# The sorting stage of a four-layer graph network: another form of the node sums, another placing of the elementwise work, another pacing of the passes

### Which function is being tuned?

```python
def _layernorm(x, axis=-1, eps=1e-05):
    m = jnp.mean(x, axis=axis, keepdims=True)
    v = jnp.var(x, axis=axis, keepdims=True)
    return (x - m) / jnp.sqrt(v + eps)
...
        def _forward(h, W, c, edge_index):
            N = h.shape[0]
            f = h + EPS
            f = f * CLIP / jnp.maximum(CLIP, _norm(f))
            fn = _norm(f)
            p = jnp.tanh(fn) * f / fn
...
            Mp = p @ W
            pn = _norm(p)
...
    x = _layernorm(x + _L0_gnn_ref(x, L0_gnn_W, L0_gnn_c, edge_index), axis=-1)
    x = _layernorm(x + _L1_gnn_ref(x, src, dst, L1_gnn_W1_1, L1_gnn_W2_1, L1_gnn_W1_2, L1_gnn_W2_2), axis=-1)
    x = _layernorm(x + _L2_gnn_ref(x, edge_index, L2_gnn_W, L2_gnn_att_src, L2_gnn_att_dst, L2_gnn_bias), axis=-1)
    x = _layernorm(x + _L3_gnn_ref(x, edge_index, edge_attr_16, batch0, L3_gnn_W, L3_gnn_a), axis=-1)
```

### What was edited?

The row sums of a pass are taken by three matmuls with `stat` as weights and 512 moving columns, copied out of PSUM by ScalarE, and brought back to the nodes by four transposes of 10 rows. SP loads x a second time, straight into the tile that is stored to T0, paced by the step; GpSimd keeps only the node numbers and the scatters. Of the 98 normalisations VectorE does 21 and ScalarE 77. In the first order passes lie on two steps of five, behind it on every even step; the halves of `factors` become 56 and 42 passes.

```diff
-    pass_steps = [n for n in range(STEPS) if n % 3 != 2 and n + 1 not in turns][:CH]
+    pass_steps = [n for n in range(STEPS) if (n % 5 in (0, 2) if n < LENGTH else n % 2 == 0)][:CH]
...
-        return pass_steps[BATCH * b + BATCH - 1] + 5
+        return pass_steps[BATCH * b + BATCH - 1] + 9
...
+    def norm_step(m):
+        if m < SOONER:
+            return max(batch_step(m // BATCH) + 2, 32 + 3 * m)
+        return LENGTH + 2 + 2 * (m - SOONER)
+
+    def by_vector(m):
+        return m >= SOONER and m % 3 == 2
...
+    def filed_in(n):
+        return [m for m in range(CH) if 4 * m // 3 == n]
...
-                def file_x(m):
-                    sp.wait_ge(file_made.sem, file_made.after(m, "rows"))
-                    sp.wait_ge(file_made.sem, file_made.after(m, "node"))
-                    sp.dma_start(chunk_rows(g.T0, m, W0), flat(filed[:, m % 2, :, :])).then_inc(filed_x[m % 2], 16)
+                def file_in(m):
+                    h = m % 2
+                    sp.wait_ge(file_cleared, 1)
+                    if m >= 2:
+                        sp.wait_ge(filed_x[h], m // 2 * 16)
+                    rows = filed[:, h, :, 0:D]
+                    if m < CH - 1:
+                        sp.dma_start(rows, node_rows(x, m)).then_inc(file_loaded[h], 16)
...
-                    file_made.done(gp.tensor_copy(filed[:, m % 2, :, 0:D], xin[:, m % 4, :, :]), "rows")
-                    file_made.done(gp.tensor_scalar(filed[:, m % 2, :, W0 - 1], node_f[:, :], float(m * NODES), None, ALU.add), "node")
-
-                def norm_rows(m):
-                    h = m % 4
-                    gp.wait_ge(scaled.sem, scaled.after(m // BATCH, "offset"))
-                    gp.wait_ge(xr_loaded[h], rows_in(m))
-                    gp.wait_ge(x1_stored[h], m // 4 * 16)
-                    halfway.done(gp.tensor_tensor(x1[:, h, :, 0:D], xr[:, h, :, :], per_node(inverse[:, m, :]), ALU.mult))
-                    gp.wait_ge(halfway.sem, halfway.after(m))
-                    x1_pool.done(gp.tensor_tensor(x1[:, h, :, 0:D], x1[:, h, :, 0:D], per_node(offset[:, m, :]), ALU.add))
...
+                    numbers_made.done(gp.tensor_scalar(filed[:, m % 2, :, W0 - 1], node_f[:, :], float(m * NODES), None, ALU.add))
...
+                    halfway.done(v.tensor_tensor(x1[:, h, :, 0:D], xr[:, h, :, :], per_node(inverse[:, m, :]), ALU.mult))
+                    v.wait_ge(halfway.sem, halfway.after(vector_norms.index(m)))
+                    x1_dve.done(v.tensor_tensor(x1[:, h, :, 0:D], x1[:, h, :, 0:D], per_node(offset[:, m, :]), ALU.add))
...
+                def added(m):
+                    t.wait_ge(squared.sem, squared.after(m))
+                    if m:
+                        t.wait_ge(sum_act.sem, sum_act.after(m - 1))
+                    for i, rows in enumerate((xt[:, m % 4, :], squares[:, m % 2, 0, :], squares[:, m % 2, 1, :])):
+                        last = t.matmul(summed[:, :], lhsT=g.stat[:, i, :, :].rearrange("p a k -> p (a k)"), rhs=rows, start=(i == 0), stop=(i == 2))
+                    sum_pe.done(last)
+
                 def nodes(m):
-                    t.wait_ge(squared.sem, squared.after(m))
+                    t.wait_ge(sum_act.sem, sum_act.after(m))
...
-                        for i, rows in enumerate((xt[:, m % 4, :], squares[:, m % 2, 0, :], squares[:, m % 2, 1, :])):
-                            last = t.matmul(by_node[:, q, :], lhsT=rows[:, q * P:(q + 1) * P],
-                                            rhs=g.stat[:, i, :, :].rearrange("p a k -> p (a k)"), start=(i == 0), stop=(i == 2))
+                        last = t.transpose(by_node[:, q, :], sums[:, m % 2, q * P:(q + 1) * P], g.ident[0:2 * STATS, 0:2 * STATS])
...
-                    for m in passed(n - 1):
+                    for m in passed(n - 2):
                         projected(m)
+                    for m in passed(n - 5):
+                        added(m)
+                    for m in passed(n - 7):
+                        nodes(m)
                     for m in passed(n + 1):
                         turned_rows(m)
-                    for m in passed(n - 3):
-                        nodes(m)
...
+                def sums_out(m):
+                    a.wait_ge(sum_pe.sem, sum_pe.after(m))
+                    if m >= 2:
                         a.wait_ge(node_pe.sem, node_pe.after(m - 2))
-                    squared.done(a.activation(squares[:, m % 2, :, :], both_t[:, :, :], ACT.Square))
+                    sum_act.done(a.activation(sums[:, m % 2, :], summed[:, :], ACT.Copy))
```

More of the change, by code:

```diff
@@ L395, in order_edges @@
     LAID = LENGTH + 9
-    BATCH, POOLED, HALF = 7, 56, CH // 2
-    pass_steps = [n for n in range(STEPS) if n % 3 != 2 and n + 1 not in turns][:CH]
+    BATCH, SOONER = 7, 35
+    FIRST_HALF = 56
+    pass_steps = [n for n in range(STEPS) if (n % 5 in (0, 2) if n < LENGTH else n % 2 == 0)][:CH]
     pass_of = {n: m for m, n in enumerate(pass_steps)}
@@ L405, in batch_step @@
     def batch_step(b):
-        return pass_steps[BATCH * b + BATCH - 1] + 5
+        return pass_steps[BATCH * b + BATCH - 1] + 9
     def batched(n):
         return [b for b in range(CH // BATCH) if batch_step(b) == n]
[L411 to L421, removed]
+    def norm_step(m):
[4 more added lines that the diff above has]
+        return m >= SOONER and m % 3 == 2
     def normed(n):
-        return pool_normed(n) + act_normed(n)
+        return [m for m in range(CH) if norm_step(m) == n]
+    def filed_in(n):
+        return [m for m in range(CH) if 4 * m // 3 == n]
     SEGMENTS = 28
-    factor_starts = [max(batch_step(HALF // BATCH - 1) + 2, LENGTH + 2)]
-    factor_starts.append(max(batch_step(CH // BATCH - 1) + 3, factor_starts[0] + SEGMENTS + 1))
+    halves = (range(0, FIRST_HALF), range(FIRST_HALF, CH))
+    factor_starts = [max(batch_step(FIRST_HALF // BATCH - 1) + 2, LENGTH + 2), batch_step(CH // BATCH - 1) + 2]
     def filed_cols(n):
[L431 to L435, removed]
+        return [m for half, start in zip(halves, factor_starts) for m in half if start + SEGMENTS + (m - half[0]) // 3 == n]
+    assert factor_starts[0] + SEGMENTS < factor_starts[1] and factor_starts[1] + SEGMENTS < STEPS
+    assert all(norm_step(m) >= batch_step(m // BATCH) + 2 for m in range(CH)) and norm_step(CH - 1) < STEPS - 3
+    assert FIRST_HALF % BATCH == 0 and pass_steps[-1] + 10 < STEPS
+    vector_norms = [m for m in range(CH) if by_vector(m)]
+    scalar_norms = [m for m in range(CH) if not by_vector(m)]
     ctx = ExitStack()
@@ L448, in order_edges @@
         keys = sb("sort_keys", [P, ORDERS, IN_E + 1], I32)
-        work = sb("sort_work", [P, IN_E * 16 + 3 * COLS + 5 * T])
+        work = sb("sort_work", [P, max(IN_E * 16, 14 * FIRST_HALF * GROUP) + 3 * COLS + 5 * T])
         attrs = work[:, 0:IN_E * 16].rearrange("p (t k) -> p t k", k=16)
@@ L459, in order_edges @@
         xt, squares = sb("pr_xt", [P, 4, NODES // 2]), sb("pr_squares", [P, 2, 2, NODES // 2])
+        sums = sb("pr_sums", [2 * STATS, 2, NODES // 2])
         x_turned, both_t = ps("pr_turned", [P, NODES // 2]), ps("pr_both_t", [P, 2, NODES // 2])
+        summed = ps("pr_summed", [2 * STATS, NODES // 2])
         by_node = ps("pr_by_node", [P, GROUP // 2, 2 * STATS])
@@ L470, in order_edges @@
         level, ln_eps = sb("pl_level", [P, P]), sb("pl_ln_eps", [P, 1])
-        scratch = work[:, IN_E * 16:]
+        scratch = work[:, max(IN_E * 16, 14 * FIRST_HALF * GROUP):]
         ordered = scratch[:, 0:3 * COLS].rearrange("p (w n) -> p w n", w=3)
@@ L488, in order_edges @@
         turned_pe, landed = Engine(sem("sort_turned_pe"), "key other contrib"), Engine(sem("sort_landed"), "key other contrib")
[L490 to L493, removed]
+        x_loaded, file_cleared = sem.quad("pr_loaded"), sem("pr_file_cleared")
+        file_loaded, filed_x, numbers_made = sem.pair("pr_file_loaded"), sem.pair("pr_filed"), Step(sem("pr_numbers_made"))
+        turn_pe, both_pe, sum_pe, node_pe = (Step(sem(f"pr_{q}")) for q in ("turn_pe", "both_pe", "sum_pe", "node_pe"))
+        x_act, squared, sum_act, node_act = (Step(sem(f"pr_{q}")) for q in ("x_act", "squared", "sum_act", "node_act"))
         to_act, from_act, fa_dve = sem("fa_to_act"), sem("fa_from_act"), sem("fa_dve")
@@ L499, in order_edges @@
         scaled = Engine(sem("pl_scaled"), "inverse offset")
-        x1_act, x1_pool, halfway = (Step(sem(f"pl_{q}")) for q in ("x1_act", "x1_pool", "x1_halfway"))
+        x1_act, x1_dve, halfway = (Step(sem(f"pl_{q}")) for q in ("x1_act", "x1_dve", "x1_halfway"))
         def after_norm(engine, m):
-            if m < POOLED:
-                engine.wait_ge(x1_pool.sem, x1_pool.after(m))
+            if by_vector(m):
+                engine.wait_ge(x1_dve.sem, x1_dve.after(vector_norms.index(m)))
             else:
-                engine.wait_ge(x1_act.sem, x1_act.after(m - POOLED))
+                engine.wait_ge(x1_act.sem, x1_act.after(scalar_norms.index(m)))
```

(93 more changed lines are left out.)

### What does the profiler show before the change?

The page is one execution under the profiler, slowest core; times in us unless marked ns, Lnnn a source line. Parts: engine busy times, 40 slices in busy tenths (PEclk is TensorE's granted clock), DMA queues, the critical chain, the costliest instruction groups (busy, mean ns, idle before and its releaser), DMA issues. The chain is left out here.

```text
span 8008.1 us, 79691 instructions
## 1 busy us (share of the span) xinstructions
PE 3054.5 (38%) x15477; PEld 2682.3 (33%) x15477; DVE 5462.4 (68%) x16234; ACT 2800.3 (35%) x6111; POOL 5534.3 (69%) x5455
## 2 busy tenths in 40 slices
PE   6999210211111116666656635455400000362322
PEld 4666210211111116666646634444400000252221
DVE  6677983877777756777779969999734443463764
ACT  2333550433333334444435536666500000121211
POOL 2442677777777767777757747777567777777677
PEclk8776555555555557878766655555555555576555
DMA  2343450111111114555469944444321111663321
GB/s 87 129 133 105 57 65 14 27 25 26 26 25 25 26 41 151 160 169 166 155 230 327 327 143 153 151 144 150 128 59 46 45 44 45 140 225 108 97 92 61
DMA packets 596808, 865.90 MB, mean 108 GB/s; under 512 B 267587, under 2 KB 281139, under 8 KB 590060
## 3 DMA queue, kind: packets, MB, share of 16 engines
q1 hardware_dynamic: 382812, 686.47, 26.0%
q0 software_dynamic: 163408, 175.42, 10.6%
q10 hardware_dynamic: 50240, 0.60, 0.6%
HBM read 393.46 MB, written 482.24 MB: 109 GB/s over the span
## 5 line engine op out<-in xcount | busy, mean ns | idle before, releaser
L2479 PE MATMUL e_turned<-ident,e_own_x 128*128 128x128 f32 x196 | 54.6, 434 | 1322.4 <-DVE e_own_x L2067 1322.4
L1340 POOL DMA_INDIRECT e_other<-X,index x392 | 436.1, 1112 | 171.1 <-issue 116.4
L1328 POOL DMA_INDIRECT e_ahead<-XA,index x392 | 413.5, 1055 | 178.8 <-issue 119.1
L3108 POOL DMA_INDIRECT e_got<-G,index x392 | 412.4, 1052 | 174.9 <-issue 113.3
L3730 POOL DMA_INDIRECT out_rows<-e4s_out,index x392 | 417.6, 1065 | 165.3 <-issue 118.8
L2000 POOL DMA_INDIRECT X<-e_row,index x392 | 420.4, 1073 | 124.1 <-issue 119.1
L164 POOL DMA_INDIRECT T<-slot_at,home_row x393 | 406.0, 1033 | 144.0 <-issue 142.1
L2628 POOL DMA_INDIRECT e_got<-X,index x392 | 412.1, 1051 | 119.5 <-issue 119.5
L2625 POOL DMA_INDIRECT e_mine<-X,index x392 | 401.7, 1025 | 130.4 <-issue 119.2
L3539 POOL DMA_INDIRECT rows<-X,index x392 | 397.1, 1013 | 131.5 <-issue 131.5
L1988 POOL DMA_INDIRECT e_mine<-T,index x392 | 394.4, 1006 | 127.7 <-issue 113.7
(11 more groups left out here) (704 smaller groups left out, 14101.7 us busy)
## 6 DMA issues: line engine op xcount, KB each, us to landing
XA<-e_n_xa SPq DMA_DIRECT2D x49, 1056.0 KB, 5.4
SUMS<-e_state SPq DMA_DIRECT2D x49, 1056.0 KB
e4n_n_xa<-XA SPq DMA_DIRECT2D x49, 1056.0 KB, 5.2
X<-e_n_row SPq DMA_DIRECT2D x49, 576.0 KB
T<-sort_filed SPq DMA_DIRECT2D x98, 280.0 KB
X<-pl_x SPq DMA_DIRECT2D x98, 268.0 KB, 3.3
e_n_x<-X SPq DMA_DIRECT2D x49, 536.0 KB
B<-e_n_b SPq DMA_DIRECT2D x49, 528.0 KB
```

Of the source, the lines that this page charges most:

```text
L1328: gp.indirect_dma_start(out=ahead[:, b, j, :], out_offset=None, in_=g.XA[0:SLOTS, :], in_offset=bass.IndirectOffsetOnAxis(ap=index_of(g, 0 ...
L1340: gp.indirect_dma_start(out=other[:, h, j, :], out_offset=None, in_=others[:, :], in_offset=bass.IndirectOffsetOnAxis(ap=index_of(g, s, 1, ...
L3108: gp.indirect_dma_start(out=got[:, h, j, :], out_offset=None, in_=g.G2[:, :], in_offset=bass.IndirectOffsetOnAxis(ap=index_of(g, s, 1, n, ...
```

### How long did it take before?

| | before |
|---|---|
| median of 3 runs | 8033.82 us (8025.3 to 8053.64) |
| the profiled execution: its own time, its span | 8009.85 us, 8008.1 us |
| busy over the span: PE, DVE, ACT, POOL | 3054.5, 5462.4, 2800.3, 5534.3 us |
| mean granted TensorE clock | 0.603 |
| wait of ACT ahead of its first instruction, for VectorE's preparation | 70.1 us |

### Did it help?

New time over old: 0.9688, so faster.

| | before | after |
|---|---|---|
| median | 8029.56 us (8013.85 to 8053.64) | 7781.11 us (7775.57 to 7786.79) |
| ratio | | 0.9688, 95% interval 0.9662 to 0.9714 |
| span of the profiled execution | 8008.1 us | 7779.2 us |
| mean granted clock of TensorE | 0.603 | 0.628 |

The kernel became 248 us faster. The forecast had the direction and 150 us of it; the measured time lies under the range of 7,800 to 7,965 us.

What follows compares the result with a forecast made beforehand. The prediction took the first order's sort, slowed by a full TensorE, to bound the kernel through the scatters' start. 145 steps, each 1.1 us shorter, save 160 us, about 150 remaining: 7,885 us, range 7,800 to 7,965 us.

Steps and rivals of the forecast that it cites:

- the end of the stage: Sorting stage: GpSimd's 393 scatters into T0, 550 us from near 810 us, end it; their start sets the kernel's end.
- what held the sort back: First order: TensorE is full, busy 35.6 us of 40, and ScalarE, in order behind it, holds its copies back.
- the pacing of the node passes: First order: a pass in two of five steps instead of nearly two of three; TensorE needs 3.2 to 4.0 us a step.
- the price of the wide matmuls: Node sums on TensorE: three wide matmuls at 1.7 us cost 5.1 us a pass against 4.5 us, transposes on top.
- the time of a compare-exchange step: Sort of the first order: 4.0 us a step instead of 5.1, saving 160 us over 145 steps before the scatters.
- TensorE's need of a pass: Node passes beside the sort: 8 to 10 us of TensorE for each pass.
- contention, named and not priced: VectorE during the sort: it loses its contention with GpSimd's elementwise work, as far as there is any; no size given.
- The second order: Second sort: inherits 43 passes and 21 normalisations, takes 550 us instead of about 460, ending near 1,200 to 1,220 us.
- the two engines finish almost together: End of the sorting stage: VectorE and GpSimd both finish near 1,200 us, so about 150 of the 160 us remain.

### Why the forecast of 7,885 us was short of the gain

**What was right.** The forecast read the end of the stage from GpSimd's scatters, and the start of these from the end of the first order. Both hold: the start moved from 815.4 to 541.5 us, and the next stage's first gather from 1,364.8 to 1,121.5 us. It read TensorE as what held the sort back, and named the pacing of the node passes (the rounds of 1,024 nodes beside the sort) as what helps. In the kernel before that reading fits: between 100 and 500 us TensorE was busy 371.4 us, 4.6 us in each compare-exchange step of 4.94 us, and it hardly waited for the other engines:

```profile
L1050 PE MATMUL pr_both_t<-pr_xt,pl_level 128*128 128x512 f32 x104 | 83.8, 899 | 7.4 <-ACT pr_squares L1116 7.3
...
L1040 PE MATMUL pr_turned<-ident,pr_x 128*128 128x128 f32 x204 | 39.5, 327 | 20.7 <-ACT pr_xt L1110 20.6
```

The pacing is the main cause of the gain. With passes on nearly two of three steps again, as before the change, and nearly all else as changed, the kernel took 8,076.7 us, 0.4% more than the kernel before (interval 0.28 to 0.55%). The new pacing with both the old sums and a GpSimd busy elementwise kept 191 of some 250 us; there TensorE's work in a step was 2.9 us, and VectorE, busy 372.2 us of 400, set the step of 3.57 us between 100 and 500 us. That run keeps three smaller parts of the change (the loads of x, the placing of the normalisations, the order of the work within a step); what they add to the 191 us is not shown.

**First step that failed: the price of the wide matmuls.** The forecast took 1.7 us for each of the three wide matmuls from the level matmul of the kernel before, whose records took 940 ns (a float32 matmul shows as two), and so 5.1 us a pass, more than the 4.5 us of the old sums. Measured were 2.9 us, in records of 592 to 604 ns, and 3.4 us with the transposes, less than the old sums' 4.4 us. The granted clock had risen from 0.72 to 0.90 between 100 and 500 us; the two levels are 1.2 and 2.4 GHz, so TensorE was at the upper one most of the time. The level matmul, which the edit left as it was, became shorter as well: its median record fell from 1,038 to 595 ns. With the old, narrow sums (10 moving columns) put back at the same pacing the clock fell to 0.70. The Trainium skill, "TensorE: Matmul & The Clock Gate", part 1 (The HAM clock gate), says that activity releases the throttle. By the busy share alone these traces don't follow that: 371 us busy of 400 with narrow sums had 0.72, 303 us with wide ones had 0.91. Yet the form and its clock were worth little here: with the narrow sums the scatters started 31 us later, and the intervals of the two times overlap.

**Second step that failed: the time of a compare-exchange step.** 4.0 us were forecast while the first order is sorted; its 145 steps, from 70 us to the start of the scatters, took (541.5 - 70) / 145 = 3.25 us each. This is the term that carried the error: 145 x 0.75 = 109 us in the start of the scatters, and the gain was 98 us larger than forecast. TensorE's need of a pass was taken as 8 to 10 us, against (332.6 us less some 30 us of turning) / 50 passes = 6.0 us measured. At 0.4 passes a step that is 2.4 us, so TensorE left the path and VectorE's own work set the step: its five instructions take 2.83 us. The wide sums are only part of the excess. The forecast priced TensorE's work by the busy times of groups of rows, and these overlap: in the kernel before they add up to 459.8 us between 100 and 500 us, where TensorE was busy 371.4. A pass before the change comes to 8.5 us by the groups and to some 6.8 us by the busy time of the engine (371.4 us less 20 us of turning, over 52 passes).

**Third step that failed: contention, named and not priced.** The forecast mentioned that VectorE loses its contention with GpSimd "as far as there is any". The traces had the price: VectorE's compare on 128x256 took 608 ns on average between 100 and 500 us, while GpSimd worked elementwise, and 418 ns later in the kernel before, between 850 and 1,050 us, when GpSimd only issued its scatters:

```profile
L725 DVE TENSOR_TENSOR sort_swap<-sort_key 128x256 int32<-128x256 f32 x43 | 18.0, 418 | 1.4 <-DVE node_cols L855 0.4
```

All five instructions together shrank by 0.70 us a step. With 198 us of unrelated GpSimd work on a private tile put back, the compare was at 631 ns, the scatters started 63 us later and the kernel lost 0.6%, about 46 us. The Trainium skill, "GPSIMD Engine Reference", section 1 (Specifications), lists GpSimd's interfaces to SBUF as shared with VectorE, with contention for instructions that have two SBUF inputs; the compares are such, and the trace agrees. So contention is the largest single part of the 109 us. With the GpSimd work and the old sums both put back the scatters started 65 us later, a step of 3.70 us: the two do not add up, and the other 44 us are what the pacing, with the smaller parts of the change, was worth beyond the forecast.

**What the forecast did not see: neighbouring passes.** TensorE's work in a step is not the whole reason for the pacing. With a pass on every even step TensorE was busy 374.4 us of 400, 2.9 us a step, and a step took 3.1 us. But with the old pacing and the wide sums it was busy only 302.9 us of 400, 4.2 us a step, and a step took 5.6 us. In that kernel passes lie on steps that follow each other, in the changed order of the work. Then TensorE's projection of one pass waits for ScalarE's squares of the pass before, ScalarE's copy waits for rows that TensorE turns last in its step, and the spare copy of the sort stands in the same queue of ScalarE: a loop of 6.3 us on TensorE and 2.4 us on ScalarE that hardly overlap, 8.7 us a pass. With an unchanged number of passes moved onto neighbouring steps, the scatters started 29 us later and the ratio to the kernel before went from 0.9688 to 0.9744. The kernel before turned the rows ahead of its node sums, and its TensorE waited only 7.3 us of 400 for the squares, so this loop does not explain its 4.94 us. How the whole price of the old pacing in the changed kernel divides between its higher rate, its neighbours and the new order stays open, since two passes in three steps can't be placed without neighbours and the old order was not tried.

**The second order.** 550 us were forecast for it and an end of the scatters near 1,200 us. They ended near 1,101 us, as they had begun 110 us before the forecast. VectorE then set the end, 577 us after their start, because its layout waited 38.6 us for data that SP stored only after the columns. That the two engines finish almost together was forecast, and held.

### What carries over to other kernels?

Where side work runs beside a chain of steps, divide each engine's busy time by the number of steps: two kernels here had TensorE busy 371 and 374 us of 400, and one took 4.94 us a step, the other 3.10. When in-order queues hand a piece of work back and forth, read the waits of each pair in both directions too: if A waits for B, B for A, and neither is full, try spacing the pieces before shortening them, so that the hand-over of one piece falls into a step in which the next has not begun. Do not add up the busy times of groups that overlap on one engine. And price contention from the trace itself, by the mean of one instruction in a stretch with and in a stretch without the neighbour.

### What did the runs show of the hardware that was not expected?

- TensorE's granted clock between 100 and 500 us went with the form of the matmuls more than with the busy share: 0.70 to 0.72 with 10 moving columns under weights of 128x128 (328 to 371 us busy of 400), 0.85 to 0.99 with 512 columns under 10 columns of weights (303 to 374 us busy).
- Elementwise work of GpSimd on data of its own stretched VectorE's compares with two SBUF inputs by half on average (425 to 631 ns). Most were not touched (median 427 ns); some took up to 1,070 ns.
